# Two transformer layers with experts on one core: another batch order in the mixer, and its first norm and constants moved into the expert stage

### What does this kernel compute?

```python
h = _layernorm(x) * (1 + ca) + sa
x = x + ga * _L0_attn_ref(h, ...)           # attention in windows of 64, then an MLP
h = _layernorm(x) * (1 + cb) + sb
x = x + gb * _L0_ffn_ref(h, ...)            # below
...
h = _layernorm(x) * (1 + ca) + sa           # second layer, its own modulation
x = x + ga * _L1_attn_ref(h, ...)           # linear attention, 16 heads
h = _layernorm(x) * (1 + cb) + sb
x = x + gb * _L1_ffn_ref(h, ...)            # grouped-query attention, RMS norm, top-2 of 8 experts

def _L0_ffn_ref(x, scores, expert_weights, expert_indices, w1, w2, bias):
    xf = x.reshape(-1, hs)                              # 8192 rows
    flat_idx = expert_indices.reshape(-1)               # 1024 tokens x 2
    flat_w = expert_weights.reshape(-1)
    order = jnp.argsort(flat_idx)
    tok = order // top_k                                # below 1024: batches 0 and 1 alone
    xs = xf[tok]
    h = gelu(ragged_dot(xs, w1, tokens_per_expert))
    ys = ragged_dot(h, w2, tokens_per_expert)
    ys = ys * flat_w[order][:, None]
    out = jnp.zeros_like(xf).at[tok].add(ys)
    return out.reshape(sl, bs, hs) + bias
```

### What was edited?

1. The mixer, and behind it the second layer's experts, take the batches in the order 2, 3, 4, 0, 1, 5 to 15. Everything addressed by batch (`x`, modulation, source rows, output) goes by `BATCH[b]`.
2. In the first layer's experts VectorE multiplies each output row by its weight as it copies it out of PSUM. The two weights of a token travel in the row's last two columns (zero before), and the right one is chosen by three small operations per tile in `place_rows`.
3. The block of the first layer's experts no longer reads rows back nor adds them. The mixer block reads those of batches 0 and 1 and adds them on VectorE in its opening, two row tiles at a time; it waits for the sent rows in front of these loads.
4. Masks and constants of the mixer are made by GpSimd between the row sends of tiles 3, 5 and 7 and of tile 18; one constant by VectorE after tile 8.
5. The norm of the mixer's first batch (now batch 2) is made by VectorE in the expert block, after `copy_out` of tile 21 and ahead of `copy_hidden` of tile 22, the last. It uses `emit_layernorm` with `emit_rsqrt` (statistics, their sums, eleven small steps, four row operations).

```diff
+BATCH = (2, 3, 4, 0, 1) + tuple(range(5, B))
...
# first layer's local attention, columns behind each normalised row
-                dve.memset(expert_norm[g][:, :, D + 2:D + 4], 0.0)
+                dve.tensor_copy(expert_norm[g][:, :, D + 2:D + 4],
+                                m.route_w0[:, g * (NT * TOPK):(g + 1) * (NT * TOPK)].rearrange("p (t k) -> p t k", k=TOPK))
...
# routed_experts_block, SyncE
-            for u in range(2):
-                sp.wait_ge(sent[u], 16 * ((NTILE0 + 1 - u) // 2))
-            for j in range(NT // 2):
-                sp.dma_start(got[:, 2 * j:2 * j + 2, :, :]...)
...
# GpSimd; the bodies of the three functions are memset, iota and affine_select, moved from the mixer block
+                if i == 3:
+                    plain_constants()
+                if i == 5:
+                    mask_rows()
+                if i == 7:
+                    mask_columns()
+                if i == NTILE0 - 5:
+                    pool.wait_ge(consts, 10)
+                    pool.wait_ge(m.mixer_w_in, 16 * MIXER_LOADS)
+                    pool.tensor_copy(m.gate_cols[:, :, 0:E], m.gate_w[:, :, :]).then_inc(consts, 1)
-            for t in range(NT):
-                pool.wait_ge(gated, t + 1)
-                xt = m.x[:, t * D:(t + 1) * D]
-                pool.tensor_tensor(xt, xt, acc[:, t, :], ALU.add).then_inc(x_ready, 1)
...
# VectorE, copy_out
-                dve.tensor_copy(ys[:, i % 2, :], bank(m, 4 + i % 2)[:, 0:D]).then_inc(y_ready, 1)
+                dve.tensor_scalar(ys[:, i % 2, :], bank(m, 4 + i % 2)[:, 0:D], weight[:, i % 2:i % 2 + 1], None,
+                                  ALU.mult).then_inc(y_ready, 1)
...
# VectorE, place_rows: change = w1 - w0; change *= second; weight = change + w0
+                dve.tensor_tensor(change[:, u], xs[:, i % WB0, D + 3:D + 4], xs[:, i % WB0, D + 2:D + 3], ALU.subtract)
+                dve.tensor_tensor(change[:, u], change[:, u], second[:, u], ALU.mult).then_inc(change_ready, 1)
+                dve.tensor_tensor(weight[:, u], change[:, u], xs[:, i % WB0, D + 2:D + 3], ALU.add)
...
+            def mixer_norm():
+                step = Steps(dve, m.norm0_s, (B + NG) * LN_STEPS, LN_STEPS)
+                emit_layernorm(dve, step, m, [m.x[:, (BATCH[0] * NT + t) * D:(BATCH[0] * NT + t + 1) * D] for t in range(NT)],
+                               m.xn0_ready, None, all_rows_read)
+                step.close()
+
+            def all_rows_read():
+                dve.wait_ge(xT_done, NTILE0)
...
             for i in range(NTILE0):
                 copy_hidden(i)
                 place_rows(i)
                 if i + 2 < NTILE0:
                     copy_rows(i + 2)
                 copy_out(i)
+                if i == 8:
+                    dve.memset(m.k_stack[K_SCORE:K_FULL, :, :], 1.0)
+                if i == NTILE0 - 2:
+                    mixer_norm()
...
# mixer_block, SyncE
+            for g in range(ROWS_MOE0 // S):
+                sp.dma_start(expert_gate[g], mods_dram[0, g, 2:3, :].partition_broadcast(P)).then_inc(got_in[g], 16)
+            for u in range(2):
+                sp.wait_ge(m.sent0[u], 16 * ((NTILE0 + 1 - u) // 2))
+            for g in range(ROWS_MOE0 // S):
+                sp.dma_start(got[g].rearrange("p t k d -> p t (k d)"), chosen_out0[g * S * TOPK:(g + 1) * S * TOPK, :]
+                             .rearrange("(t p k) d -> p t (k d)", p=P, k=TOPK)).then_inc(got_in[g], 16)
...
# mixer_block, VectorE
+            def add_experts(g):
+                step = Steps(dve, sum_s, 1 + 6 * g, 6)
+                dve.wait_ge(got_in[g], 32)
+                first, gate = got[g][:, :, 0, :], expert_gate[g]
+                for h in range(2):
+                    half = first[:, 2 * h:2 * h + 2, :]
+                    step(dve.tensor_tensor(half, half, got[g][:, 2 * h:2 * h + 2, 1, :], ALU.add))
+                    step.settle()
+                    step(dve.tensor_tensor(half, half, gate.to_broadcast([P, 2, D]), ALU.mult))
+                    step.settle()
+                    x_half = halves(m.x[:, g * (NT * D) + h * (2 * D):g * (NT * D) + (h + 1) * (2 * D)])
+                    step(dve.tensor_tensor(x_half, x_half, half, ALU.add))
+                step.settle()
+                step.close()
...
-            normalise_first_batch()
-            add_second_batch()
+            def opening():
+                first_stats(1, 1)
+                first_stats(1, 0)
+                first_variance(1)
+                add_experts(0)
+                key_values_sum(0)
+                divide(0, 0)
+                divide(0, 1)
+                divide(0, 2)
+                divide(0, 3)
+                first_newton(1)
+                add_experts(1)
+                gate(0, 0)
+                gate(0, 1)
+                second_stats(0, 0)
```

More of the change, by code:

```diff
@@ L118, in allocate @@
     m.x_third = ctx.enter_context(nc.semaphore("x_third"))
-    m.cols1_in = ctx.enter_context(nc.semaphore("second_columns_in"))
+    m.sent0 = [ctx.enter_context(nc.semaphore(f"expert_rows_sent{u}")) for u in range(2)]
     m.bias1_in = ctx.enter_context(nc.semaphore("second_bias_in"))
@@ L179, in mixer_weights @@
     m.n1w = sb("n1w_rows", [P, D])
+    m.block_mask = sb("block_mask", [P, HPC1, DH1])
+    m.head_mask = sb("head_mask", [P, HPC1])
+    m.before = sb("before", [P, P], BF16)
+    m.ones_bf = sb("ones_bf", [P, P], BF16)
+    m.expert_i = sb("expert_i1", [P, E], I32)
+    m.token_i = sb("token_i", [P, 2 * NT], I32)
+    m.gate_cols = sb("gate_columns", [P, C, VW])
+    m.v_one = sb("v_one", [P, NT, D // HPAIR, HPAIR + 1])
+    m.v_tile = sb("v_tile", [P, 2, NT, HKV, VW])
+    m.k_stack = sb("k_stack", [K_FULL, HKV, S], BF16)
+    m.max_part = sb("max_part", [P, 2 * NMP], BF16)
+    m.load_before = sb("load_before", [P, NT, E], BF16)
+    m.ln_eps = sb("ln_eps", [P, 1])
+    m.norm_eps = sb("norm_eps", [P, 1])
 def loop(nc, eng, start, end):
@@ L553 @@
 LOCAL_LOADS = 10
+MIXER_LOADS = 13 + 4 * C
 def load_x(sp, m, I, b, done):
@@ L1568, in routed_experts_block @@
         ys = sb("ys_e", [P, 2, D])
-        got = sb("got_e", [P, NT, TOPK, D])
         second = sb("second_e", [P, 2])
+        change = sb("change_e", [P, 2])
+        weight = sb("weight_e", [P, 2])
         place = sb("place_e", [P, 2], U32)
-        rows2 = sb("rows2", [P, NG, 2, D])
+        rows2 = sb("rows2", [P, NG, D])
         rows2_in = sem("b_rows2_in")
-        sent = [sem(f"b_sent{u}") for u in range(2)]
-        got_in = [sem(f"b_got_in{j}") for j in range(NT // 2)]
+        sent = m.sent0
         second_ready = sem("b_second_ready")
         place_ready = sem("b_place_ready")
-        first_ready = sem("b_first_ready")
-        gated = sem("b_gated")
-        dve_s = sem("b_dve_steps")
+        change_ready = sem("b_change_ready")
+        weight_ready = sem("b_weight_ready")
+        consts = sem("b_mixer_constants")
+        masks = sem("b_mixer_masks")
         xT_done = sem("b_xT_done")
@@ L1621, in _, with plain_constants @@
         def _(pool):
+            def plain_constants():
+                pool.memset(m.ln_eps[:, :], LN_EPS).then_inc(consts, 1)
+                pool.memset(m.norm_eps[:, :], EPS_NORM).then_inc(consts, 1)
+                pool.memset(m.ones_bf[:, :], 1.0).then_inc(consts, 1)
+                pool.memset(m.load_before[:, :, :], 0.0).then_inc(consts, 1)
+                pool.memset(m.gate_cols[:, :, :], 0.0).then_inc(consts, 1)
+                pool.memset(m.max_part[:, :], 0.0).then_inc(consts, 1)
+                pool.iota(m.expert_i[:, :], [[1, E]], base=0, channel_multiplier=0).then_inc(consts, 1)
+                pool.iota(m.token_i[:, :], [[P, 2 * NT]], base=-2 * S, channel_multiplier=1).then_inc(consts, 1)
+                pool.memset(m.v_one[:, :, :, :], 1.0).then_inc(consts, 1)
@@ new lines, in mask_rows @@
+            def mask_rows():
+                pool.memset(m.head_mask[:, :], 1.0).then_inc(masks, 1)
+                pool.memset(m.block_mask[:, :, :], 1.0).then_inc(masks, 1)
+                pool.memset(m.before[:, :], 1.0).then_inc(masks, 1)
+                pool.memset(m.v_tile[:, :, :, :, :], 0.0).then_inc(masks, 1)
+                pool.wait_ge(masks, 4)
+                pool.memset(m.v_tile[:, :, :, :, DHQ:DHQ + 1], 1.0).then_inc(masks, 1)
+                pool.affine_select(out=m.head_mask[:, :], in_=m.head_mask[:, :], compare_op=ALU.is_ge, fill=0.0, base=0,
+                                   pattern=[[-DH1, HPC1]], channel_multiplier=1).then_inc(masks, 1)
+                pool.affine_select(out=m.block_mask[:, :, :], in_=m.block_mask[:, :, :], compare_op=ALU.is_ge, fill=0.0,
+                                   base=0, pattern=[[-DH1, HPC1], [0, DH1]], channel_multiplier=1).then_inc(masks, 1)
@@ new lines, in mask_columns @@
+            def mask_columns():
+                pool.wait_ge(masks, 7)
+                pool.affine_select(out=m.head_mask[:, :], in_=m.head_mask[:, :], compare_op=ALU.is_ge, fill=0.0,
```

(97 more changed lines are left out.)

95 lines of the change are left out of this document (25 added, 70 removed).

### What did one profiled run look like?

The page is one execution under the profiler, slowest core; times in us unless marked ns, Lnnn a source line. Parts: engine busy times, 40 slices in busy tenths (PEclk is TensorE's granted clock), DMA queues, the critical chain, the costliest instruction groups (busy, mean ns, idle before and its releaser), DMA issues. The chain is left out here.

```text
span 3210.4 us, 58010 instructions
## 1 busy us (share of the span) xinstructions
PE 3007.8 (94%) x19318; PEld 1851.8 (58%) x19318; DVE 2189.5 (68%) x6661; ACT 1564.2 (49%) x3534; POOL 1207.6 (38%) x1525
## 2 busy tenths in 40 slices
PE   6799999999998995899999999999999968999996
PEld 3566766666665673344444444444444327888886
DVE  6777777777763324678888888888888852445545
ACT  3456556565652112466666666666666631111111
POOL 2123223232234113233444444444443243455554
PEclk8899999999999997899999999999999989999998
DMA  8111010010122981221222222222222207999995
GB/s 290 6 37 60 33 64 33 33 64 33 51 82 98 318 280 35 59 62 56 74 74 77 77 77 77 77 77 77 77 77 73 79 33 215 241 274 273 273 267 159
DMA packets 290912, 354.82 MB, mean 111 GB/s; under 512 B 49855, under 2 KB 240178, under 8 KB 290624
## 3 DMA queue, kind: packets, MB, share of 16 engines
q1 hardware_dynamic: 261632, 313.41, 30.9%
q0 software_dynamic: 28464, 34.71, 5.0%
q10 hardware_dynamic: 544, 3.15, 0.3%
HBM read 234.16 MB, written 122.34 MB: 111 GB/s over the span
## 5 line engine op out<-in xcount | busy, mean ns | idle before, releaser
L2859 DVE TENSOR_REDUCE negmax<-psum 128x1 f32<-128x512 f32 x1024 | 669.3, 684 | 123.0 <-PE psum L3416 117.8
L2476 ACT ACTIVATE pT<-psum 128x512 f32<-128x512 f32 x1024 | 576.8, 600 | 254.9 <-PE psum L3443 221.4
L3416 PE MATMUL psum<-k_stack,q_stack 96*128 96x512 bf16 x1024 | 356.0, 388 | 11.1 <-DVE negmax L2859 8.0
L3443 PE MATMUL psum<-q_stack,k_stack 99*128 99x512 bf16 x1024 | 347.6, 381 | 8.9 <-ACT pT L2476 6.2
L4040 POOL DMA_INDIRECT src_rows<-ye,place x142 | 222.4, 1566 | 283.4 <-DVE ye L4092 221.3
L944 ACT ACTIVATE probs<-probs,negmax 128x256 f32<-128x256 f32 x512 | 252.8, 495 | 124.4 <-DVE negmax L1035 122.7
L4057 ACT ACTIVATE actT_x<-psum 128x512 f32<-128x512 f32 x142 | 84.8, 597 | 440.0 <-PE psum L4182 440.0
L3457 PE MATMUL psum<-pT,v_tile 128*32 128x512 f32 x2048 | 272.5, 604 | 1.6 <-ACT pT L2476 1.0
L4182 PE MATMUL psum<-xT_x,w_x 128*128 128x256 f32 x1136 | 258.2, 381 | 1.2 <-DVE xT_x L4067 1.2
L4194 PE MATMUL psum<-w_x,actT_x 128*128 128x256 f32 x1136 | 256.6, 380 | 0.0
L1035 DVE CUSTOM_DVE_ANT_0 probs<-psum,band_mask 128x256 f32<-128x256 f32 x512 | 181.4, 421 | 104.5 <-PE psum L1308 104.1
(11 more groups left out here) (410 smaller groups left out, 5592.5 us busy)
## 6 DMA issues: line engine op xcount, KB each, us to landing
w_x<-in_L_ffn_w_dram SPq DMA_DIRECT2D x142, 512.0 KB, 5.2
w_e<-in_L_ffn_w_dram SPq DMA_DIRECT2D x46, 1024.0 KB, 6.4
q_stacks<-q_part SPq DMA_DIRECT2D x192, 128.0 KB
q_stack<-q_stacks SPq DMA_DIRECT2D x64, 384.0 KB, 3.7
padded<-w_e SPq DMA_DIRECT2D x32, 650.0 KB, 6.0
xe<-padded SPq DMA_DIRECT2D x71, 260.0 KB, 5.4
gate_rows<-mods SPq DMA_DIRECT2D x66, 256.0 KB, 5.4
src_e<-src_rows SPq DMA_DIRECT2D x30, 512.0 KB, 6.5
```

Of the source, the lines that this page charges most:

```text
L2476: act.activation(pT[:, 4 * (s % 2) + r, :], bank(m, 2 + n % 2), ACT.Exp, scale=float(DHQ) ** -0.5)\
L2859: dve.tensor_reduce(negmax[:, p // REP, h:h + 1], bank(m, max_bank(b, 16 * g + p)), AX.X, ALU.max, negate=True).then_inc(max_read, 1)
L3416: pe.matmul(bank(m, max_bank(b, 16 * g + p)), q_stack[0:K_SCORE, h, t * P:(t + 1) * P], k_stack[0:K_SCORE, g, :], start=True, stop=True).t ...
L3443: pe.matmul(bank(m, 2 + n % 2), k_stack[:, g, kc * P:(kc + 1) * P], q_stack[:, REP * g + r, :], start=True, stop=True).then_inc(sT_done, 1)
```

### How long did it take before?

| | before |
|---|---|
| median of 3 runs | 3214.14 us (3205.98 to 3215.07) |
| profiled execution, its own time | 3212.12 us |
| span of its profile | 3210.4 us |
| PE busy (share of the span) | 3007.8 us (94%) |
| DVE busy | 2189.5 us (68%) |
| ACT busy | 1564.2 us (49%) |
| POOL busy | 1207.6 us (38%) |
| mean granted TensorE clock | 0.971 of full |
| window 1120 to 1160 us (first layer's experts): PE busy, DMA share | 40.00 of 40.00 us, 0.89 |
| window 1220 to 1230 us: PE busy, granted clock | 0.00 of 10.00 us, 0.52 |
| window 1230 to 1240 us: PE busy, granted clock | 1.94 of 10.00 us, 0.50 |

### What was predicted before the run?

Where the change acts, a chain and not an engine was taken as the bound. Saving 15.8 us less 5.4 for the norm, plus perhaps 1 for the clock, gave 11 off 3214.1: 3203 us, range 3194 to 3213.

### Did it help?

Change in run time: -0.2%.

| | before | changed |
|---|---|---|
| median | 3213.76 us (3205.98 to 3219.06) | 3206.72 us (3199.73 to 3213.11) |
| ratio to before | | 0.998, 95% interval 0.9974 to 0.9987 |
| span of the profile | 3210.4 us | 3204.7 us |
| PE busy | 3007.8 us | 3010.0 us |
| DVE busy | 2189.5 us | 2198.0 us |

The changed kernel is faster by 7 us, or 0.2%: inside the predicted range, 3.7 us above the predicted 3203, and not beyond the 0.3% that the prediction's likeliest case asked for. Taken from the ratio, as in the table of the experiments, the gain is 6.4 us, with an interval of 4.2 to 8.4.

The account below looks back on a forecast made before the run.

Parts of the forecast that it names:

- likeliest case: Whole kernel: faster by over 0.3%, chance 0.56; within 0.3% had 0.37, slower 0.07.
- The gap and what it is worth: Between expert stage and mixer: sum leaves the gap, first modulation near 1223.4 instead of 1239.2, 15.8 us saved.
- That the norm lies on the path: VectorE between row copy of tile 21 and hidden copy of tile 22: norm costs about 5.4 us, all on the path.
- The clock: TensorE restarts after shorter gaps at a higher granted clock: perhaps 1 us more gain.
- The opening behind the first modulation: Mixer's opening: no loss foreseen there except 0 to 1 us for the second sum on VectorE.
- The sum: Total of the terms: 15.8 us saved less about 5.4 for the norm, net about 10.4, perhaps 1 us more.
- The sums on VectorE: Mixer: batches 0 and 1 summed in VectorE's waits; the second, about 4 us before the gating, may cost 0 to 1.
- The rival on the slower side: Expert stage: GpSimd fills and longer VectorE chain hold up loads, 1 us on each of 23 tiles, about 3226 us; slower 0.07.

### Why the time fell inside the range, and which terms were wrong

**The main cause.** The kernel became 6 to 7 us faster because it starts the mixer with a batch that has no expert rows, so that reading back, weighing and adding those rows no longer stands between two stages. With TensorE held back until that sum was done and nothing else altered, the changed kernel took 3220.05 us instead of 3206.72: 13.3 us more. The interval from the row send of tile 21, the last but one of 23 tiles, to the first modulation of the mixer fell from 26.64 to 18.89 us, by 7.75. With the norm of the mixer's first batch left in the mixer it fell by 10.08, and with that norm spread over three earlier waits of VectorE by 15.94. The change puts the norm on VectorE in front of the last tile's hidden copy instead, and that gives back 8.19 of the 15.94: the kernel with the norm spread took 3198.43 us, 8.3 us less than the changed one. Where the change put it, the norm lost more on that interval than leaving it in the mixer would have, by 2.33 us.

**The gap and what it is worth: right.** The prediction said that 15.8 us lie in the gap, by ending the stage at the last row send and leaving only the table load at the mixer's start. With the norm out of the way the interval fell by 15.94 us.

**That the norm lies on the path: right, and mis-sized.** It was sized at 5.4 us, from the statistics, their sums, eleven small steps and the rows. Its own length came out so, 5.42 us (1210.09 to 1215.51), and TensorE waited 6.33 us for the copy instead of 1.01, which is 5.32 more. But the last output matmul group behind it then took 6.59 us instead of 3.72. The norm cost 8.19 us on the interval, not 5.4. This step failed: a wait of TensorE was priced by its length alone.

**The clock: wrong in sign.** The prediction added about 1 us of gain, since TensorE would restart after shorter gaps at a higher granted clock. At the mixer's start the gap was shorter, 5.20 us instead of 19.97, and the granted clock was 0.50 again: the first transposes took 1.94 us in both kernels. The first queries didn't gain either: their group took 6.12 us in the changed kernel and 5.45 before. And in front of the mixer the clock was lost. Before, the last matmul group of the experts ran behind a wait of 1.01 us, at a granted clock of 1.00. In the changed kernel it stands behind 6.33 us without matmuls, and from 1217 to 1220 us it was granted 0.50, which is 1.2 of 2.4 GHz. With 12 matmuls whose result nobody reads put into that wait, the group took 3.72 us again at 1.00, though it began just as long after the hidden copy's start, 1.34 us, in both. The Trainium skill says in "TensorE: Matmul & The Clock Gate", part 1 on the clock gate, that "the default state is throttled, and activity releases the throttle"; the trace agrees, with 0.50 behind the wait and 1.00 behind the filler matmuls.

**The opening behind the first modulation: left out.** The prediction let every microsecond won at the first modulation pass to the end, but for 0 to 1 us of the second sum. From there to the end of the matmul group that sums keys and values the changed kernel took 22.83 us (1229.89 to 1252.72) and the one before 18.82 (1239.17 to 1257.99): 4.01 us are lost. Of these, 2.19 are a later start of the group, and 1.82 are the group itself, which took 3.86 us at a granted clock of 0.50 behind a wait of 4.42 us, and 2.04 before behind one of 3.00. In the changed kernel GpSimd waits until 1240.02 for gate rows that are queued behind the expert rows, and then its additions and its query and key features (3.23, 2.77 and 2.76 us) follow each other without a pause up to that group. With the norm left in the mixer, which makes the first modulation come 5.86 us later than with the norm spread, the same loads delayed nothing: 18.82 us again. Loading the gate rows first was no cure: the stretch took 22.21 us and the time was the same. How the 2.19 us divide between the loads, the clock of the first queries and VectorE beside GpSimd is not shown.

**The sum.** Predicted on the interval to the first modulation: 15.8 - 5.4 + 1 = 11.4 us. Measured: 7.75. Of the 3.65 us between them 2.87 is the clock of the last group and about 1 the clock gain that didn't come; the other terms were 0.2 better than predicted. In the two profiled executions the changed kernel is 1.53 us ahead when tile 21 is sent, 9.28 at the first modulation, 5.27 at the end of the key-value group and 5.7 at the end of the span. Of the 1.53, 0.82 were there when the expert stage began; the changed kernel and its variants, which are alike up to there, differ by 2.0 us at that point (1025.05 to 1027.08), so this part may be chance. The times cannot decide how much of the 7.75 reaches the end: their interval is 4.2 to 8.4 us. Two terms, 2.87 us in the last group and 4.01 in the opening, were missing from the prediction, and about 1 us of gain didn't come; with all three put right its sum would have been 3.7 us (11.4 - 2.87 - 4.01 - 1 + 0.2), a little under that interval. So it is in part luck that the time came within 4 us of the predicted one, and what made up the difference is not shown.

**The likeliest case: wrong.** "Faster by over 0.3%" had 0.56, on a gain of 11 us against a bound of 9.6. The lost clock of the last group alone does not explain it: with the filler matmuls, which gave it back, the ratio was 0.9974 (0.9964 to 0.9985), still within 0.3% by its middle. With the norm spread over VectorE's waits it was 0.9958.

**The sums on VectorE: a small cost, not settled in time.** They were said to be free for batch 0 and to cost 0 to 1 us for batch 1. The first one runs from 1236.53 to 1241.31, well ahead of the key-value sums that VectorE needs at 1252.83, but its end lies beside GpSimd's first additions: these took 3.23 us, and 2.77 with the gate rows first, when no sum ran beside them. The second one collides with the norm of the next batch on GpSimd. The row before, and the timeline of the changed kernel:

```profile
1263.62 2.33 POOL L2248 TENSOR_TENSOR xn<-x,mv_x 128x256 f32<-128x256 f32 x4 [7.81 <-DVE rstd_x L2726]
```

```profile
1258.12 0.69 DVE L2756 TENSOR_TENSOR pT<-pT 128x512 f32<-128x512 f32 x1
1258.41 3.93 POOL L2255 TENSOR_TENSOR xn<-x,mv_x 128x256 f32<-128x256 f32 x4 [9.70 <-DVE rstd_x L2724]
...
1260.77 1.10 DVE L2756 TENSOR_TENSOR pT<-pT 128x512 f32<-128x512 f32 x1
```

The four GpSimd operations took 3.93 us instead of 2.33, and the VectorE operation 1.10 instead of the 0.69 that the same line took at 1258.12. The Trainium skill says in "SBUF — State Buffer", under who interferes with whom, that a VectorE instruction with two inputs in SBUF contends with a GpSimd instruction that reads SBUF; the trace agrees, with 3.93 against 2.33 us. What this costs the end was not measured by itself; the next batch's first transposes came 12.95 us behind the key-value group (1252.72 to 1265.67), and 12.94 before (1257.99 to 1270.93).

**The rival on the slower side** was that the fills on GpSimd and the longer VectorE chain slow every tile. It didn't come: near the end of the expert stage TensorE was busy 6.00 of 6.00 us at a granted clock of 1.00, and from the stage's first transposes to the row copy of tile 21 it took 183.76 us (1025.93 to 1209.69) against 184.52 before (1026.75 to 1211.27).

### What carries over to other kernels?

Work that is moved into an earlier stage is nearly free only in a wait of its engine that is long enough for it; ahead of the last tile, where TensorE has nothing else to do, the norm's 5.4 us cost 8.19, and 5.86 in the next stage. Price a new wait of TensorE of several microseconds by its length and also by the group behind it at half clock, here 2.87 us. Follow the chain past the point where the gain appears: loads moved into the next stage's start can delay it, here by 4.01 us together with the clock. And where a stage ends with a read-back, look for a part of the next stage that needs none of it: with the norm left in the mixer that was worth 10.08 us on the path here.

### What did the runs show of the hardware?

- A wait of 1.01 us left the granted clock at 1.00, one of 6.33 us was followed by 0.50, and 5.34 us of matmuls into an unused bank inside that wait, with 1.15 us left, kept it at 1.00. The group behind took 3.72, 6.59 and 3.72 us.
- The length of the wait alone did not decide what the group behind took. The key-value group took 2.04 us behind a wait of 3.00 us before, 3.53 behind a wait of 3.00 us with TensorE held back for the sum, and 3.86 behind 4.42 us in the changed kernel.
- Between the end of the last row send's issue and the first instruction of the next stage lay 2.8 us in the changed kernel and four of its variants (1225.77 to 1228.60 in the changed kernel, 1217.93 to 1220.77 with the norm spread) and 3.1 us with the norm in the mixer (1217.48 to 1220.57).
- A load took longer behind others in its queue. Behind two loads of 1 MB the gate rows ended GpSimd's wait 9.4 us after their issue (1230.63 to 1240.02), ahead of them 4.4 us (1228.80 to 1233.19).
